# Last sums of groups 0 and 1 of a two-layer cross-attention kernel: ScalarE and GpSimd in place of VectorE

## What was changed

Four of the eight `finish` calls, those of groups 0 and 1, leave VectorE's program. ScalarE writes the scaled projection of each of these sequences to `O` (`scale_project1`), at places between and behind its last copies, and GpSimd adds it to `X1` (`add_early`) at the end of its program. The stores of groups 0 and 1 wait for GpSimd's sums; the stores of groups 2 and 3 for VectorE's, with lower counts. TensorE's three waits for free banks wait for ScalarE's reads.

```diff
--- before.py
+++ after.py
@@ -34,6 +34,8 @@
 CQ, CE = DQ // 128, E // 128
 STATS = PER + 2 * PER
 FCN = DQ + 2
+
+EARLY = 2
 
 
 G1, BQ1, BK, BV = 0, 4, 6, 12
@@ -217,7 +219,8 @@
         exp1_done, sum1_inverted = sem("exp1_done"), sem("sum1_inverted")
         prob1T_ready, prob1T_copied = sem("prob1T_ready"), sem("prob1T_copied")
         ctx1T_ready, c1T_copied = sem("ctx1T_ready"), [sem(f"c1T_copied{g}") for g in range(NG)]
-        proj1_ready, final_added = sem("proj1_ready"), sem("final_added")
+        proj1_ready, proj1_scaled = sem("proj1_ready"), sem("proj1_scaled")
+        early_added, final_added = sem("early_added"), sem("final_added")
 
         block = stack.enter_context(nc.Block())
 
@@ -262,11 +265,14 @@
             sp.dma_start(Y1T[:].rearrange("p b k -> p (b k)"), y1T).then_inc(y1T_loaded, 16)
             for g in range(NG - 1):
 
-                sp.wait_ge(final_added, PER * g + PER)
+                if g < EARLY:
+                    sp.wait_ge(early_added, PER * g + PER)
+                else:
+                    sp.wait_ge(final_added, PER * (g - EARLY) + PER)
                 sp.dma_start(sequences(out, g), X1[g][:, :, 0:DQ]).then_inc(stored, 16)
             for b in range(PER):
 
-                sp.wait_ge(final_added, PER * (NG - 1) + b + 1)
+                sp.wait_ge(final_added, PER * (NG - 1 - EARLY) + b + 1)
                 sp.dma_start(out[PER * (NG - 1) + b], X1[NG - 1][:, b, 0:DQ]).then_inc(stored, 16)
 
             sp.wait_ge(stored, 16 * (NG - 1 + PER))
@@ -375,6 +381,11 @@
                 pool.wait_ge(bias_ready, 1)
                 pool.wait_ge(o_added, g + 1)
                 pool.tensor_tensor(X1[g][:, :, 0:DQ], O[g][:], twice(bias_row[:]), ALU.add).then_inc(o_biased, 1)
+
+            def add_early(g, b):
+
+                pool.wait_ge(proj1_scaled, PER * g + b + 1)
+                pool.tensor_tensor(X1[g][:, b, 0:DQ], X1[g][:, b, 0:DQ], O[g][:, b, :], ALU.add).then_inc(early_added, 1)
 
             constants()
             repeat_b1()
@@ -412,6 +423,10 @@
             bias_o(3)
             root_out(2)
             root_out(3)
+            add_early(0, 0)
+            add_early(0, 1)
+            add_early(1, 0)
+            add_early(1, 1)
 
         @block.scalar
         def _(act):
@@ -578,6 +593,12 @@
             def copy_ctx1(g):
                 act.wait_ge(ctx1T_ready, g + 1)
                 copy(c1T[g][:], bank[C1T_BANK[g]][:, 0:256], c1T_copied[g])
+
+            def scale_project1(g, b):
+                act.wait_ge(sum1_inverted, g + 1)
+                act.wait_ge(proj1_ready, PER * g + b + 1)
+                act.activation(O[g][:, b, :], bank[PROJ1_BANK[g][b]][:, 0:256], ACT.Copy,
+                               scale=ri1[g][:, b:b + 1]).then_inc(proj1_scaled, 1)
 
             act.dma_start(X[0][:].rearrange("p b d -> p (b d)"), x[0]).then_inc(x_loaded[0], 16)
             act.dma_start(WqT[0][:].rearrange("p e d -> p (e d)"), wqT[0]).then_inc(WqT_loaded[0], 16)
@@ -648,8 +669,12 @@
             exps1(3, 1)
             copy_prob1T(2)
             copy_prob1T(3)
+            scale_project1(0, 0)
             copy_ctx1(2)
+            scale_project1(0, 1)
             copy_ctx1(3)
+            scale_project1(1, 0)
+            scale_project1(1, 1)
 
         @block.tensor
         def _(pe):
@@ -965,14 +990,14 @@
             project1(1, 1)
             turn_probs1(3, 0)
             turn_probs1(3, 1)
-            pe.wait_ge(final_added, 1)
+            pe.wait_ge(proj1_scaled, 1)
             context1(2)
             context1(3)
             project1(2, 0)
-            pe.wait_ge(final_added, 2)
+            pe.wait_ge(proj1_scaled, 2)
             project1(2, 1)
             project1(3, 0)
-            pe.wait_ge(final_added, 3)
+            pe.wait_ge(proj1_scaled, 3)
             project1(3, 1)
 
         @block.vector
@@ -1312,10 +1337,6 @@
             invert_sums1(0)
             invert_sums1(1)
             invert_sums1(2)
-            finish(0, 0)
-            finish(0, 1)
-            finish(1, 0)
-            finish(1, 1)
             invert_sums1(3)
             finish(2, 0)
             finish(2, 1)
```

## The computation

```python
# layer 0
out_a = _cma(text, audio, ...)          # x with ctx_512
out_v = _cma(text, video, ...)          # x with fside
output = out_a + out_v + text
residual = output
x = _ln(output, ln_g, ln_b) @ fc_W + fc_b + residual
# layer 1
Q = einsum('bqd,dh->bqh', x, Wq) + bq
K = einsum('bkd,dh->bkh', ctx_512, Wk) + bk
V = einsum('bkd,dh->bkh', ctx_512, Wv) + bv
scores = einsum('bqh,bkh->bqk', Q, K) * scale
weights = softmax(scores, axis=-1)
attended = einsum('bqk,bkh->bqh', weights, V)
out = einsum('bqh,hd->bqd', attended, Wo) + bo
return x + out
```

## The kernel as it stood

| what | value |
|---|---|
| time, median of 3 runs | 71.38 us |
| time of the profiled execution | 71.81 us |
| its span on the core shown (core 4, the slowest) | 70.0 us |
| spans of the 8 cores | 68.7 to 70.0 us |
| TensorE matmul busy | 62.8 us (90%) |
| VectorE busy | 49.4 us (71%) |
| ScalarE busy | 40.2 us (57%) |
| GpSimd busy | 31.0 us (44%) |
| granted TensorE clock, mean of core 4 | 1.000 |

### One profiled run, no edit

How to read it: one execution, slowest core, us unless ns; L and a number is a source line. 1 busy time by engine, 2 the same in 40 slices (tenths; PEclk the granted TensorE clock), 3 DMA queues, 4 the chain that set the end, 5 groups by cost and what they waited for, 6 DMA issues and landing times.

```text
span 70.0 us, 1405 instructions; the slowest of 8 cores (68.7 to 70.0 us)
## 1 busy us (share of the span) xinstructions
PE 62.8 (90%) x434; PEld 57.1 (82%) x434; DVE 49.4 (71%) x184; ACT 40.2 (57%) x128; POOL 31.0 (44%) x51
## 2 busy tenths in 40 slices
PE   4998359999999996999999999999999999999920
PEld 4997237798978994999899999999989897978900
DVE  0080489199999849645719999989989995887450
ACT  0733026684997999997999964026030585486200
POOL 5143040818568509978894270459986000000000
PEclk9999999999999999999999999999999999999999
DMA  0889899999999830000000000000000000002635
GB/s 2 253 154 188 291 294 313 321 287 305 229 348 258 315 129 7 5 0 0 0 9 0 0 0 0 0 0 5 0 0 9 0 5 0 0 0 83 217 125 175
DMA packets 3991, 7.57 MB, mean 108 GB/s; under 512 B 400, under 2 KB 1680, under 8 KB 3984
## 3 DMA queue, kind: packets, MB, share of 16 engines
q1 hardware_dynamic: 3552, 6.70, 31.3%
q10 hardware_dynamic: 432, 0.79, 5.0%
HBM read 6.44 MB, written 1.05 MB: 107 GB/s over the span
## 4 chain that ended last, share of the span: by engine, by line
PE 71%; DMA 12%; ACT 6%; DVE 4%; issue 2%; SPq 1%; DVEq 0%
PE bank L665 23%; DMA second<-in_all 12%; PE bank L658 6%; PE bank L808 6%; PE bank L660 5%; PE bank L659 5%; PE bank L764 4%; PE bank L865 3%; PE bank L848 3%; PE bank L859 3%; PE bank L836 3%; PE bank L795 3%; PE bank L801 2%; DVE X L1207 2%; PE bank L778 2%; ACT prob L542 2%
## 5 line engine op out<-in xcount | busy, mean ns | idle before, releaser
L665 PE MATMUL bank<-xT,A 128*128 128x256 f32 x32 | 7.7, 383 | 0.0
L665 PEld LDWEIGHTS bank<-xT,A 128*128 128x128 f32 x32 | 5.8, 190 | 0.9 <-issue 0.3
L310 POOL TENSOR_TENSOR rstd<-wide_var,nhalf 128x4 f32<-128x4 f32 x4 | 4.2, 1056 | 4.0 <-DVE wide_var L1086 3.9
L542 ACT ACTIVATE prob<-bank,nmax 128x128 f32<-128x128 f32 x16 | 5.7, 377 | 0.1
L672 PE MATMUL bank<-zeros 128*128 128x128 f32 x22 | 4.8, 402 | 1.0 <-POOL zeros L282 1.0
L325 POOL TENSOR_TENSOR prob<-prob,ri 128x512 f32<-128x512 f32 x4 | 4.2, 1044 | 3.2 <-DVE ri L1142 3.2
L306 POOL TENSOR_TENSOR rstd<-wide_var,nhalf 128x2 f32<-128x2 f32 x4 | 2.9, 729 | 5.8 <-DVE wide_var L1070 5.8
L377 POOL TENSOR_TENSOR X<-O,bias_row 128x512 f32<-128x512 f32 x4 | 5.0, 1286 | 0.7 <-ACT bias_row L419 0.7
L672 PEld LDWEIGHTS bank<-zeros 128*128 128x128 f32 x22 | 4.4, 305 | 1.0 <-POOL zeros L282 1.0
L419 ACT ACTIVATE xT<-bank 128x512 f32<-128x512 f32 x6 | 3.6, 598 | 2.7 <-PE bank L836 2.7
L1060 DVE BATCH_NORM_STATS2 st<-X 128x6 f32<-128x256 f32 x8 | 3.0, 415 | 2.9 <-DMA X<-in_all 2.9
(11 more groups left out here) (149 smaller groups left out, 192.9 us busy)
## 6 DMA issues: line engine op xcount, KB each, us to landing
YV<-in_all SPq DMA_DIRECT2D x4, 256.0 KB, 9.9
X<-in_all SPq DMA_DIRECT2D x3, 256.0 KB, 9.3
value_w<-in_all SPq DMA_DIRECT2D x2, 384.0 KB, 10.0
out<-X SPq DMA_DIRECT2D x3, 256.0 KB, 2.1
row<-in_all SPq DMA_DIRECT2D x1, 640.0 KB, 14.1
WqT<-in_all ACTq DMA_DIRECT2D x2, 257.0 KB, 7.8
turned<-in_all SPq DMA_DIRECT2D x1, 512.0 KB, 14.7
Y1T<-in_all SPq DMA_DIRECT2D x1, 512.0 KB, 16.6
```

The costliest lines, as they stand in the source:

```text
L310: pool.tensor_tensor(rstd[g][:, PER:STATS], wide_var[g][:, PER:STATS], nhalf[:], ALU.pow).then_inc(yv_rooted, 1)
L542: last = act.activation(prob[g][:, j, :], bank[T_BANK[g]][:, 128 * j:128 * j + 128], ACT.Exp, bias=nmax[g][:, j:j + 1], scale=1.0, accum_o ...
L665: last = pe.matmul(dst, lhsT, rhs, start=(k == 0), stop=(k == len(terms) - 1))
```

## Measured

The kernel now needs 3.8% more time.

The changed kernel takes 74.02 us (median of 6 runs, 73.75 to 75.5) where the kernel before takes 71.41 us, now the median of 6 runs as well: a ratio of 1.0376, with an interval of 1.0332 to 1.0419, so slower by 2.6 us. All eight cores are later: their spans are 71.5 to 72.2 us, and were 68.7 to 70.0. Some executions of every kernel fall in a slower state, as the one of 75.5 us here: the times in this document are medians of all executions, the ratios and intervals are of the others alone. The profiled execution took 74.02 us; the core shown, core 5, has a span of 72.2 us.

A forecast was written before the change was run, and what follows sets the result against it. The prediction took the end to be bound by GpSimd's late additions and the one store queue behind them: nothing saved on VectorE, 2.2 to 2.5 us added, 2.2 taken, giving 73.6 us (72.7 to 74.2).

The forecast's parts named there:

- VectorE's four early sums were off the path: Kernel's end: VectorE sat idle 1.34 us before its last four sums, so moving the early four removes nothing from the path.
- ScalarE holds up TensorE: First scaling frees bank 7 late: group 2's context starts about 64.8, not 63.95; VectorE's last sum about 0.4 us later.
- GpSimd ends late and the queue passes it on: GpSimd's fourth addition ends about 68.45; stores of groups 2 and 3 stand behind group 1's; last issue +2.2 us.
- The end: the issues or the bytes: Last store issued near 69.8 instead of 67.6, or 768 KB ending the span near 72.5: growth 2.2 to 2.5 us.
- The sum by the bytes: After GpSimd's last addition, 768 KB of stores at 342 GB/s take 2.3 us, to 71.7; end near 72.5 us.
- The way to an unchanged time: Early scalings fill ScalarE's gaps, additions overlap landing stores, only jitter is left: 71.4 us; chance within 0.3%: 0.02.

## Review

### Why the prediction was right, and where a step of it was off

The time was forecast at 73.6 us (72.7 to 74.2) against 71.38 before, and is 74.02. The main cause of the slowdown is that the rows of group 1 are now ready so late that their store opens the last burst of stores. Before the change VectorE had finished them 0.34 us after the start of ScalarE's last copy of probabilities, an event that both kernels have and from which all distances here are measured. Now they wait for ScalarE's scaling and then for GpSimd's addition, whose fourth ends at +4.47 us, and then 768 KB, the stores of groups 1, 2 and 3, follow one another at 338 GB/s, from +5.4 to +7.7. Before, the last burst was the 512 KB of groups 2 and 3, from +3.6 to +5.15. The burst begins 1.8 us later and is 0.75 us longer: 2.55 of the 2.6 us.

Two steps make those rows late. With GpSimd's additions left out the kernel took 72.96 us; with TensorE in banks that are free anyway, so that it does not wait for the scalings, 72.94 us; and with both edits 71.95 us, beside 74.0 us for the changed kernel and 71.4 to 71.6 for the kernel before. By the ratios (each times 71.4 us) the change costs 2.5 to 2.7 us and with both edits 0.4 us is left. By the ends of the spans, which are surer (mean of eight cores, from the event named; single cores lie within some 0.2 us of it), the additions are worth 1.2 us, the banks 0.9 us, and 0.5 us of 2.6 is left.

**VectorE's four early sums were off the path: right.** VectorE was idle 1.34 us before its last four sums, and is idle 3.46 us now; the time that it was freed of came back as waiting. What it gained in busy time, 49.4 to 47.7 us, the end never saw.

**ScalarE holds up TensorE: right in kind, too small in size, and it reached the end by another way.** The forecast had the context of group 2 start some 0.85 us late, and by way of ScalarE's remaining instructions VectorE's last sum 0.4 us late. The contexts start 1.0 us later (+0.80 for -0.20) and the last sums 1.1 us later (+2.86 for +1.76). Three terms were mis-sized. The context had started at -0.20 before the change, and I had placed it at about -0.05. ScalarE's copy follows the start of the context by 0.75 us, and I took 0.55. And I let the sum end with the last projection, whose bank frees late, although the four sums follow one another at 0.43 us each: the first of them was delayed by the whole 1.1 us, and the last can't make that up. But the late sums cost nothing, as their rows are ready before their turn: the last sum ends at +4.64, and the last 128 KB of the burst, 0.4 us at 338 GB/s, begin at about +7.3, an estimate. What TensorE's wait costs, it costs through GpSimd: the late context holds up ScalarE's copy of it, that copy stands ahead of the second scaling, and GpSimd stands idle 0.83 us for that scaling. With TensorE in free banks the contexts were back at -0.20, the fourth addition ended at +3.58 instead of +4.47, and the span 0.9 us earlier.

**GpSimd ends late and the queue passes it on: right, and in size, with some luck.** The forecast took 0.73 us for an addition from another of the same size and put the end of the fourth 4.45 us after the last copy of probabilities; it ended 4.47 us after. The agreement is closer than its parts: the second scaling ended at +2.30 where the forecast had +2.15, and the three additions behind it ran back to back in 2.09 us where the forecast had 2.3. The Trainium skill, "GPSIMD Engine Reference", section "Engine selection", calls GpSimd about two times slower than VectorE for elementwise operations with two inputs. Here an addition took 726 ns on GpSimd and VectorE's fused scaling and addition of the same size 484 ns, and back to back one took 0.68 us and 0.43 us, a ratio of 1.5 to 1.6: the trace agrees in kind, with a smaller ratio.

**The end: the issues or the bytes.** The forecast gave 2.2 us by the last issue and 2.5 us by the bytes, and took the lower: this is the step that was off. The last issue did end 2.35 us later, but it sets nothing, as the stores ahead of it are still moving. With the store of group 1 in a second queue SyncE's last issue came 1.2 us earlier and the kernel was only 0.4 to 0.5 us faster (73.59 beside 74.00 us): the DMA share then stood at 0.90 to 1.06 for three microseconds, and all that was won is the pause of 0.5 us between the stores of groups 0 and 1. The sum by the bytes came out: forecast, the burst until +7.7 and the end at +8.5; measured, +7.7 and +8.52 on the core shown, 8.5 to 8.9 on the eight.

**The way to an unchanged time** needed the additions to hide behind stores that were still landing. They did not: the DMA engines stood still, at a share of 0.02, between the store of group 0 and that of group 1.

The two steps stand in one chain, so what they cost adds up: alone 1.2 and 0.9 us, both together 2.1 us by the ends of the spans. The ratios say 1.3 to 1.6 us each and 2.1 to 2.3 us together, with intervals of some 0.6 us to either side where one edit stands alone, and can't tell whether they overlap.

What stays open is small. The 0.4 to 0.5 us left with both edits is read from the bursts (+3.35 to +5.6 with group 1's 256 KB in it, +3.6 to +5.15 without) and was not tried by itself. Nor was a kernel tried in which only group 0 leaves VectorE.

### What to carry to other kernels

Before work is moved off an engine, look at how long that engine stands idle just before its last piece: here it was 1.34 us before the change and nothing was won. Then follow each thing the moved work releases, a bank, a buffer, a place in a queue of transfers: a piece that was harmless where it was becomes the limit when a later instruction in the same order waits for it. And ask which store opens the last burst of transfers, and how many bytes stand from there to the end. An early group whose rows come late costs twice: the stores behind it in the same queue wait for it, and its bytes join the last burst (256 KB at 338 GB/s are 0.8 us). Moving its store to another queue gave back only 0.4 to 0.5 us.

### What the runs showed of the hardware that I had not expected

ScalarE's instructions overlap: in the changed kernel a scaling started at 63.96 while the copy before it, of 0.39 us, had begun at 63.68. Single scalings last 0.47 us in the trace, but two in a row 0.85 us together, so in a row of them one costs about 0.38 us and not 0.47. The Trainium skill, "ScalarE: Activation LUTs", section "What ACT_TABLE_LOAD costs", says that such instructions back to back overlap by about 93 ns; 0.47 less 0.38 is 0.09 us, so the trace agrees.

A second issuing queue moved SyncE's last issue by 1.2 us and the end by less than half of that, as the share of the DMA engines was already near 1 (0.90, 1.02, 1.06 in three successive microseconds, at 306, 339 and 369 GB/s).

From the moment at which the rows of a store were ready to the first bytes of its burst it was 0.9 to 1.0 us in all six kernels, the issue of about 0.4 us included, and a burst of 512 KB to 1 MB then moved at 334 to 345 GB/s.
